# Slots and turns in float32r, square roots ahead of the first exp, another order

### What is the reference?

```python
x = L0_attn_a_x                                     # (16, 256, 128) float32
x = x + attn_a(layernorm(x))   # layer A: 16 heads of 8; q and k normalized per head, softmax, projection
x = x + ffn(layernorm(x))      # layer F: shared expert + top 2 of 8, silu(x w1) * (x w3), then w2
x = x + attn_b(layernorm(x))   # layer B: 16 heads of 8 with rotary tables; pairs of softmaxes, the second
                               #   weighted by -lambda; norm per head pair, projection
x = x + ffn(layernorm(x))      # layer H: the same feed-forward weights again
# in attn_a:
rms = sqrt(mean(q * q, axis=-1) + 1e-6); q = q / rms * qn_w      # the same for k
attn = softmax(q @ k.T / sqrt(8)); out = attn @ v
```

### What does the change do?

The query and key slots are now float32r tiles and are transposed with a float32r copy of the identity, written into PSUM seen as float32r; the maxima lie in the same query slots, so m_turn does the same. A new step, identity_copy on VectorE, makes the identity's copy. The numbers in PLAN are new for all layers, so that steps on each engine go in another order, with other banks and other fillers; in layer A, both sequences' roots come before the first exps.

```diff
@@ PLAN, layer A (sequence 0), (sequence 1)
-        "fill_q": ((0.60,), (15.74,)),
-        "fill_k": ((6.64,), (7.53,)),
+        "fill_q": ((0.60,), (16.50,)),
+        "identity_copy": ((6.39,), ()),
+        "fill_k": ((0.02,), (17.23,)),
...
-        "shifts": ((12.64,), (18.62,)),
+        "shifts": ((9.72,), (21.38,)),
...
-        "root": ((10.40, 10.69), (15.96, 17.96)),
+        "root": ((10.81, 11.27), (15.06, 15.73)),
...
-        "bias": ((8.42,), (23.70,)),
+        "bias": ((15.00,), (29.44,)),
...
-        "exps": ((16.15, 17.05, 18.15, 19.05, 19.96, 20.86, 21.82, 22.72),
-                   (25.40, 26.30, 27.32, 28.49, 29.78, 30.69, 32.38, 33.28)),
+        "exps": ((17.22, 18.12, 19.03, 19.93, 20.84, 21.74, 22.65, 23.55),
+                   (26.12, 27.02, 27.93, 29.10, 30.00, 30.91, 32.04, 33.21)),
...
@@ IDLE: filler matmuls ahead of a step (name, layer, sequence, index)
-    ("x_turn", "A", 0, 0): 2, ("x_turn", "A", 1, 0): 2, ("project", "A", 1, 0): 4, ("k_turn", "A", 0, 0): 7,
-    ("k_turn", "A", 0, 1): 1, ("scores", "A", 0, 0): 1, ("q_turn", "A", 0, 1): 1, ("scores", "A", 0, 1): 1,
-    ("values", "A", 0, 0): 1, ("hid_turn", "F", 1, 4): 1, ("maxima", "B", 0, 1): 1, ("x_turn", "B", 1, 0): 3,
...
+    ("x_turn", "A", 0, 0): 11, ("project", "A", 0, 0): 1, ("x_turn", "A", 1, 0): 1, ("project", "A", 1, 0): 9,
+    ("k_turn", "A", 0, 0): 2, ("q_turn", "A", 0, 0): 3, ("scores", "A", 0, 0): 5, ("q_turn", "A", 0, 1): 4,
+    ("q_turn", "A", 1, 0): 1, ("values", "A", 1, 1): 1, ("maxima", "B", 0, 1): 2, ("x_turn", "B", 1, 0): 2,
...
@@ -387,7 +389,8 @@
         squares, sums = each("squares", [P, 2, SEQ]), each("sums", [P, 2, CHUNKS * HEADS])
         rms_root, over_root = each("rms_root", [P, 2, CHUNKS * HEADS]), each("over_root", [P, 2, CHUNKS * HEADS])
         rot = each("rot", [P, 2, 2, CHUNKS * DIM])
-        qs, ks = each("qs", [P, CHUNKS, HEADS * SLOT]), each("ks", [P, CHUNKS, HEADS * SLOT])
+        qs, ks = each("qs", [P, CHUNKS, HEADS * SLOT], F32R), each("ks", [P, CHUNKS, HEADS * SLOT], F32R)
+        identity_r = sb("identity_r", [P, P], F32R)
         qt, kt, qm = (each("qt", [P, GROUPS, SEQ], F32R), each("kt", [P, GROUPS, SEQ], F32R),
                       each("qm", [P, GROUPS, SEQ], F32R))
         v1 = {"A": each("v1_a", [P, CHUNKS, HEADS, SLOT]), "B": each("v1_b", [P, CHUNKS, PAIRS, SLOT])}
@@ -415,7 +418,7 @@
         slots_filled, v_filled = [sem(f"slots_filled{s}") for s in range(MINE)], [sem(f"v_filled{s}") for s in range(MINE)]
         dots_ready, lam_ready, lam_step, lam_set = sem("dots_ready"), sem("lam_ready"), sem("lam_step"), sem("lam_set")
         w_hi_ready, w_lo_ready, wo_ready = sem("w_hi_ready"), sem("w_lo_ready"), sem("wo_ready")
-        stored, warm_ready = sem("stored"), sem("warm_ready")
+        stored, warm_ready, identity_ready = sem("stored"), sem("warm_ready"), sem("identity_ready")
         warm = sb("warm", [P, 512], BF16)
 
 
@@ -537,22 +540,24 @@
                     for q in range(2):
                         for c in range(CHUNKS):
                             ins = pe.transpose(to[:, (2 * q + c) * P:(2 * q + c + 1) * P],
-                                               of[:, c, (2 * p + q) * P:(2 * p + q + 1) * P], identity)
+                                               of[:, c, (2 * p + q) * P:(2 * p + q + 1) * P], identity_r[:])
                     return ins
 
                 def k_turn(layer, s, p):
 
                     to = claim(("k_turn", layer, s, p))
+                    pe.wait_ge(identity_ready, 1)
                     pe.wait_ge(*shift_set.upto("A", s))
                     pe.wait_ge(*lo_sb.upto(layer, s, 1))
-                    turn(to, ks[s], p).then_inc(kt_mm.of(s), 1)
+                    turn(to.bitcast(F32R), ks[s], p).then_inc(kt_mm.of(s), 1)
 
                 def q_turn(layer, s, p):
 
                     to = claim(("q_turn", layer, s, p))
+                    pe.wait_ge(identity_ready, 1)
                     pe.wait_ge(*shift_set.upto("A", s))
                     pe.wait_ge(*lo_sb.upto(layer, s, 2))
-                    turn(to, qs[s], p).then_inc(qt_mm.of(s), 1)
+                    turn(to.bitcast(F32R), qs[s], p).then_inc(qt_mm.of(s), 1)
 
                 def maxima(layer, s, i):
 
@@ -572,7 +577,7 @@
 
                     to = claim(("m_turn", layer, s, p))
                     pe.wait_ge(*mx_sb.upto(layer, s, 4 * p + 4))
-                    turn(to, qs[s], p).then_inc(qm_mm.of(s), 1)
+                    turn(to.bitcast(F32R), qs[s], p).then_inc(qm_mm.of(s), 1)
 
                 def scores(layer, s, q):
 
@@ -794,7 +799,7 @@
 
                 def fill_k(layer, s, i):
 
-                    pool.memset(ks[s][:], 0.0).then_inc(slots_filled[s], 1)
+                    pool.memset(ks[s][:].bitcast(F32), 0.0).then_inc(slots_filled[s], 1)
 
                 def fill_v(layer, s, i):
 
@@ -827,7 +832,7 @@
                     of, to, slot = ((1, ks, 1), (0, qs, 2))[i]
                     pool.wait_ge(*hi_sb.upto(layer, s, i + 1))
                     pool.tensor_tensor(slots(to[s])[:, :, slot, :], qk[s][:, of, :].rearrange("p (h d) -> p h d", d=HD),
-                                       slots(to[s])[:, :, 0, :], ALU.subtract).then_inc(lo_sb.of(s), 1)
+                                       slots(to[s])[:, :, 0, :].bitcast(F32), ALU.subtract).then_inc(lo_sb.of(s), 1)
 
                 def rope(layer, s, i):
 
@@ -888,9 +893,14 @@
             def _(dve):
                 dve.memset(warm[:], 0.0).then_inc(warm_ready, 1)
 
+                def identity_copy(layer, s, i):
+
+                    dve.wait_ge(loaded["front"], 16)
+                    dve.tensor_copy(identity_r[:], identity).then_inc(identity_ready, 1)
+
                 def fill_q(layer, s, i):
 
-                    dve.memset(qs[s][:], 0.0).then_inc(slots_filled[s], 1)
+                    dve.memset(qs[s][:].bitcast(F32), 0.0).then_inc(slots_filled[s], 1)
 
                 def stats(layer, s, i):
                     if layer == "A":
@@ -1186,7 +1196,7 @@
 
                     dve.wait_ge(slots_filled[s], 2)
                     dve.tensor_copy(shifts(qs[s]), minus_bound[:].unsqueeze(2).broadcast_to([P, CHUNKS * HEADS, 1]))
-                    dve.memset(shifts(ks[s]), 1.0).then_inc(shift_set.of(s), 1)
+                    dve.memset(shifts(ks[s]).bitcast(F32), 1.0).then_inc(shift_set.of(s), 1)
 
                 def w_high(layer, n, i):
 
@@ -1211,7 +1221,8 @@
                          "rms": rms, "q_scale": q_scale, "split": split, "rope_sin": rope_sin,
                          "qt_keep": qt_keep, "max_keep": max_keep, "ot_keep": ot_keep, "tokens": tokens, "rope_sum": rope_sum,
                          "mean": mean, "residual": residual, "gates": gates_of, "hidden": hidden,
-                         "w_high": w_high, "scales": scales, "shifts": shift, "lam": lam, "fill_q": fill_q}
+                         "w_high": w_high, "scales": scales, "shifts": shift, "lam": lam, "fill_q": fill_q,
+                         "identity_copy": identity_copy}
                 for name, layer, s, i in order(steps):
                     steps[name](layer, s, i)
 
```

More of the change, by code:

```diff
@@ L53 @@
     "A": {
[L54 to L62, removed]
-        "fill_q": ((0.60,), (15.74,)),
-        "fill_k": ((6.64,), (7.53,)),
-        "scales": ((7.02,), ()),
@@ L78 @@
-        "v_keep": ((9.87,), (24.37,)),
-        "bias": ((8.42,), (23.70,)),
[L80 to L86, removed]
-        "exps": ((16.15, 17.05, 18.15, 19.05, 19.96, 20.86, 21.82, 22.72),
-                   (25.40, 26.30, 27.32, 28.49, 29.78, 30.69, 32.38, 33.28)),
@@ L89 @@
[L89 to L97, removed]
+        "stats": ((5.10,), (6.60,)),
@@ new lines @@
+        "aggregate": ((5.63,), (8.12,)),
+        "guard": ((6.32,), (8.79,)),
+        "rstd": ((6.55,), (9.25,)),
+        "norm": ((5.93,), (8.86,)),
+        "x_turn": ((6.51,), (9.44,)),
+        "xt_keep": ((6.93,), (11.00,)),
+        "project": ((7.41, 8.06), (11.84, 12.49)),
+        "qkv_keep": ((8.32, 9.25), (12.88, 13.35)),
+        "fill_q": ((0.60,), (16.50,)),
+        "identity_copy": ((6.39,), ()),
+        "fill_k": ((0.02,), (17.23,)),
+        "scales": ((7.02,), ()),
+        "shifts": ((9.72,), (21.38,)),
@@ new lines @@
+        "lam_exp": ((59.10,), ()),
+        "lam": ((61.98,), ()),
+        "square": ((9.83, 10.16), (13.94, 14.26)),
+        "sums": ((10.38, 10.69), (14.38, 14.70)),
+        "root": ((10.81, 11.27), (15.06, 15.73)),
+        "over": ((11.35, 11.61), (15.38, 16.24)),
+        "rms": ((11.87, 12.20), (17.15, 17.94)),
+        "q_scale": ((11.00,), (17.49,)),
+        "fill_v": ((7.20,), (15.67,)),
+        "split": ((12.54, 13.82), (20.69, 21.04)),
+        "lo": ((13.05, 14.33), (21.38, 22.06)),
@@ new lines @@
+        "v_keep": ((9.90,), (18.28,)),
+        "bias": ((15.00,), (29.44,)),
+        "w_high": ((19.04,), (22.74,)),
+        "w_low": ((24.24,), (26.84,)),
+        "k_turn": ((13.97, 14.21), (22.49, 23.32)),
```

(168 more changed lines are left out.)

### What does the profiler show before the change?

One profiled execution on the slowest core, in us unless ns is written; L12 is line 12 of the kernel. 1 busy time (PEld: TensorE's weight loads), 2 busy tenths in 40 slices (PEclk: granted clock), 3 DMA queues, 4 the chain that ended last, 5 costly groups with the idle time before them and its releaser, 6 DMA issues.

```text
span 141.6 us, 3289 instructions; the slowest of 8 cores (136.5 to 141.6 us)
## 1 busy us (share of the span) xinstructions
PE 126.7 (89%) x1115; PEld 93.7 (66%) x1115; DVE 104.4 (74%) x356; ACT 90.1 (64%) x202; POOL 44.5 (31%) x72
## 2 busy tenths in 40 slices
PE   6969945999999999999998789788699999999992
PEld 2325611456467999989885446534366699999991
DVE  3399957066548998899989991598763689889941
ACT  4023699767894887297724877761679868648750
POOL 8743222942050022025501322244514285220000
PEclk9999985569999999999999959999959999999999
DMA  3479800000000000000000000000000000000101
GB/s 124 123 219 203 283 22 0 5 0 0 5 0 0 7 0 0 2 5 0 0 0 5 2 0 0 0 5 0 0 0 9 0 5 0 0 0 5 38 1 37
DMA packets 1968, 3.91 MB, mean 28 GB/s; under 512 B 160, under 2 KB 1184, under 8 KB 1952
## 3 DMA queue, kind: packets, MB, share of 16 engines
q1 hardware_dynamic: 1664, 3.09, 7.9%
q10 hardware_dynamic: 288, 0.61, 1.5%
HBM read 3.44 MB, written 0.26 MB: 26 GB/s over the span
## 4 chain that ended last, share of the span: by engine, by line
PE 72%; ACT 11%; DVE 6%; DMA 4%; issue 4%; SPq 0%; DVEq 0%
PE psum L672 12%; PE psum L600 11%; PE psum L652 6%; PE psum L654 6%; PE psum L653 6%; PE psum L662 6%; ACT probs L746 6%; PE psum L587 5%; PE psum L539 5%; DMA x<-in_x 4%; PE psum L508 3%; PE psum L533 3%; DVE qs L981 2%; PE psum L611 2%; PE psum L630 2%
## 5 line engine op out<-in xcount | busy, mean ns | idle before, releaser
L746 ACT ACTIVATE probs<-psum 128x1024 f32<-128x1024 f32 x32 | 31.2, 1027 | 7.2 <-PE psum L587 7.0
L767 ACT ACTIVATE probs<-psum,half_gates 128x128 f32<-128x128 f32 x72 | 21.7, 375 | 7.7 <-PE psum L654 4.4
L652 PE MATMUL psum<-w_hi,x_hi 128*128 128x256 f32 x72 | 22.5, 312 | 0.0
L981 DVE TENSOR_REDUCE qs<-psum 128x4 fp32r<-128x1024 f32 x16 | 19.0, 1220 | 3.2 <-PE psum L567 3.2
L508 PE MATMUL psum<-warm 128*128 128x512 bf16 x51 | 17.7, 455 | 4.0 <-ACT probs L746 1.8
L1160 DVE SCALAR_TENSOR_TENSOR probs<-probs,half_squares,psum 128x128 f32<-128x128 f32 x72 | 20.9, 341 | 0.4
L672 PE MATMUL psum<-w,probs 128*128 128x128 f32 x144 | 20.2, 277 | 0.0
L654 PE MATMUL psum<-w_hi,x_lo 128*128 128x256 f32 x72 | 20.1, 280 | 0.0
L653 PE MATMUL psum<-w_lo,x_hi 128*128 128x256 f32 x72 | 20.1, 279 | 0.0
L809 POOL TENSOR_TENSOR rstd<-vare,minus_half 128x2 f32<-128x2 f32 x8 | 5.7, 709 | 41.5 <-DVE vare L913 41.5
L672 PEld LDWEIGHTS psum<-w,probs 128*128 128x128 f32 x144 | 17.9, 191 | 0.2
(11 more groups left out here) (119 smaller groups left out, 216.7 us busy)
## 6 DMA issues: line engine op xcount, KB each, us to landing
w<-in_w SPq DMA_DIRECT2D x3, 576.0 KB, 7.9
late<-in_late SPq DMA_DIRECT2D x1, 776.0 KB, 9.7
small<-in_small ACTq DMA_DIRECT2D x1, 344.0 KB, 5.5
front<-in_front ACTq DMA_DIRECT2D x1, 256.0 KB, 3.0
x<-in_x SPq DMA_DIRECT2D x2, 128.0 KB, 4.6
out<-x SPq DMA_DIRECT2D x2, 128.0 KB, 1.9
```

Of the source, the lines that this page charges most:

```text
L652: pe.matmul(to_c, x_hi_c, hi, start=True, stop=False)
L746: act.activation(probs[s][:, 2 * (g % 4):2 * (g % 4) + 2, :, :].rearrange("p j c s -> p (j c s)"), banks(("scores", layer, s, g // 2), g % ...
L767: ins = act.activation(to[:, c, :], of[:, c, :], ACT.Tanh, scale=half_gates[s][:, c, e:e + 1])
L981: dve.tensor_reduce(to.bitcast(F32R), banks(("maxima", layer, s, i // 2), i % 2).rearrange("p (r q t) -> p r q t", r=2, q=2), AX.X, ALU.ma ...
```

### How long did it take before?

| | |
|---|---|
| time, median of 3 | 143.79 us (143.78 to 144.07) |
| the profiled execution: its time | 143.44 us |
| its span, slowest core (7) | 141.6 us, mean granted clock 0.940 |
| cores 5 and 6 | 136.7 and 136.5 us, granted clock 0.985 |
| cores 0 to 4 | 139.5, 139.7, 140.2, 140.5, 141.6 us; 0.963, 0.963, 0.963, 0.949, 0.940 |
| PE busy (matmuls) | 126.7 us, 89% |
| DVE, ACT, POOL busy | 104.4 (74%), 90.1 (64%), 44.5 us (31%) |
| filler matmuls, line 508 | 51, busy 17.7 us |
| matmuls of the turns, line 539 | 80 in 20 turns, busy 13.3 us, 5.0% of the chain that ended last |

### What happened to the run time?

Run time went down by 3.5%.

The changed kernel took 138.24 us (median of 4, 138.14 to 138.32), the one before 143.78 us beside it: a ratio of 0.9645, 95% interval 0.9557 to 0.9733, so 5.5 us by the medians and 5.1 us by the ratio (138.7 us). The executions of the kernel before spread widely, from 141.3 to 145.7 us over all the calls of this study, and a ratio leaves out those in which one die was disturbed; medians of one call are given beside it.

A forecast was written before the change was run, and what follows sets the result against it. Where the change acts, the first attention layer was taken as a chain through TensorE and ScalarE, with TensorE saturated from about 33 to 72 us. Terms: -2.6 - 2.0 + 2.2 = -2.4 us, so 141.4 us, range 138.3 to 144.6.

The forecast's parts named there:

- The square roots ahead of the first exp: First attention layer, ScalarE: two table loads of 1.28 us each go; -2.56 us, nothing charged for roots before the first exp.
- The turns: Attention layers, TensorE: float32r transposes at 0.06 instead of 0.11 us save about 4 us; half counted, -2.0 us.
- Nine more fillers ahead of the first transpose: Kernel start, TensorE: 11 instead of 2 filler matmuls delay sequence 0 by 2.0 to 3.9 us; taken as +2.2.
- The new order elsewhere: Rest of the kernel: the changed order of steps was put at nothing.
- The granted clock: TensorE, differing between cores: one lower-level stretch more or fewer moves the end by more than a term; not summed.

### Why was the prediction wrong in its size?

The prediction had 141.4 us, 2.4 us of gain, with a range from 138.3 to 144.6. Measured were 138.24 us, 5.5 us of gain, just under the range; by the ratio it is 5.1 us and 138.7 us, just inside. The direction was right. The size was not: the clock was in no term of the sum, and the order of the steps was put at nothing.

The cores' traces split the time at three events: the first transpose on TensorE, and the ends of layers A (first sequence), F (second sequence) and H (second sequence).

| stretch | slowest core before, after | fastest core before, after |
|---|---|---|
| start to the first transpose | 6.96, 9.12 (+2.16) | 6.68, 7.53 (+0.85) |
| to the end of A | 30.48, 25.97 (-4.51) | 28.06, 25.94 (-2.12) |
| to the end of F | 36.18, 35.05 (-1.13) | 36.18, 35.03 (-1.15) |
| to the end of H | 65.31, 63.72 (-1.59) | 62.93, 62.49 (-0.44) |

**The main cause** is in the second row: layer A's first sequence became 4.5 us shorter on the slowest core, as its exps no longer stand apart by two table loads and TensorE no longer falls to the lower clock level there. With sequence 1's second root put back between the first sequence's exps, and the rest of the new order kept, this stretch took 28.9 us on the slowest core and the kernel 141.28 us, 3.0 more: two table loads of 1.28 us and the root of 0.32. On the other side, the kernel before lost time to TensorE's lower clock level there. With 13 fillers more in its idle stretches, and nothing else changed, no core was at the lower level in layer A, and the stretch took 28.06 to 28.59 us on all eight cores, table loads included, against 30.05 to 30.88 on six of them before. The kernel took 140.88 instead of 143.64 us (interval of the ratio up to 1.0021). So of the 4.5 us some 2.4 went with the lower clock and some 2.1 with removed work. This is an estimate, as the parts depend on each other: how little the two table loads were worth in the old order is told next.

**The square roots ahead of the first exp, -2.6 us: right in size, in the new order only.** There they are worth the 3.0 us above. But with the root ahead in the old order the kernel took 141.93 us, and with the float32r turns alone 141.85: no gain. The prediction charged nothing for the root having to be done before the first exp. In the old order that costs it all: the root waits 1.24 us for its sum, and the first exp starts 13.16 us behind the first transpose instead of 11.64; in the new order it is 10.99. TensorE then stands idle for 3.46 us and falls to the lower level. Fillers that hold the clock there don't bring the gain back either: 140.83 us, as with fillers and the table loads left in. The Trainium skill, "ScalarE: Activation LUTs", section "Table sets: the hidden batching unit", calls for this grouping of functions by their set; the trace agrees as to the loads. In its section "What ACT_TABLE_LOAD costs" it adds a drain of about 1.38 us to each load; here the load at 20.56 us began 0.02 us after the last exp had ended, and the measured 1.28 decides.

**The turns, -2.0 us: mis-sized.** With float32 turns in the new order the kernel took 138.29 us, so they gave 0.05 us by the medians. A turn of four fell from 0.44 to 0.36 us, not to the 0.24 that was read off a float32r matmul of 256 columns: 1.6 us of TensorE in all 20, not 4. The mean core is 1.2 us faster by them (134.8 against 136.0 us), but 7 of 32 cores fell to the lower clock for one stretch in layer B, which none did with the longer turns, and such a core ends at 136.4 us. What in the shorter turns lets the clock fall wasn't tried.

**Nine more fillers ahead of the first transpose, +2.2 us: right in size.** On the slowest core the first transpose came 2.16 us later. With 2 instead of 11 the changed kernel took 135.93 us, 2.3 less by the medians of two calls, and 1.4 less on the mean core (133.3 against 134.8). This is a loss that the change carries.

**"The new order elsewhere I put at nothing": this step failed.** From the end of A to the end of F the change is 1.1 us shorter on both cores, and the float32r turns have only 0.25 us of that (35.28 us with float32 turns, against 35.03). Which swaps of steps give the rest wasn't tried, so that stays open; one step of scores (8 matmuls, 0.5 us) has merely moved ahead of the end of A. From there to the end the new order by itself gave nothing at the full clock: with float32 turns it took 63.1 us against 62.9 before, and float32r turns brought 62.5.

**The granted clock: named as a risk, left out of the sum, and it came out on the good side.** In layer A it made up the 2.4 us above. In layer B and after, the slowest core before lost 2.4 us against a core at full clock (65.31, 62.93) with two stretches at the lower level, and after 1.2 us (63.72, 62.49) with one. Together that is some 3.6 us of the slowest core's 5.1, against 3.7 of removed work and 2.2 of added fillers. The prediction also said that one such stretch moves the end by more than any of its terms; one in layer B costs 1.25 us, less than each of them, while the longer one in layer A of the old order cost the 2.4. That the fastest core gained 2.8 us, near the 2.4 forecast, is luck: it lost 0.85 us at the start, not 2.2, and won 1.1 us from A to F that no term had. What keeps the clock up in layer B more often, its 30 fillers instead of 18 or the other order, wasn't tried.

In the new order layer A hardly needs the clock: without its 27 fillers there the lower level came back on every core, the stretch to the end of A grew from 25.97 to 26.3 to 26.5 us on seven of eight cores, and the kernel took 137.78 us, no more than with them. The Trainium skill, "TensorE: Matmul & The Clock Gate", section "What's actually happening", has two levels that follow how busy the engine was, and the rows of the old order with the root ahead show both: after the idle stretch of 3.46 us two scores steps took 0.80 us each, at the full clock 0.51.

### What carries over to other kernels?

Before a table switch is moved, ask when its operand is ready: the load that goes is only a gain if the function put ahead doesn't make the first of the others wait. Where the slowest of eight cores sets the time, read fastest and slowest core apart, and count from the first step that differs between them: a saving of work shows on the fastest, and can vanish on the slowest in one more stretch at the lower clock. Before a shorter stretch is booked as a gain, count its instructions, since a step may only have moved to the stretch before. Fillers ahead of a step on the chain cost time in full (nine of them 1.4 us on the mean core, 2.3 by the medians), and are worth it only if the clock that they hold is needed by what comes next.

### What did the runs show of the hardware?

A float32r transpose of 128x128 isn't half of a float32 one: 0.09 against 0.11 us from start to start, though a float32r matmul of 256 columns steps by 0.12. With float32r turns in place of float32 ones more cores fell to the lower clock in layer B: 7 of 32 against none in the new order, and in the old order all eight cores of the profiled execution against six. The cause wasn't isolated. A lower-clock stretch costs by what it falls on: 2.4 us in layer A of the old order, about 0.4 in layer A of the new one (without the fillers that held the clock), 1.25 in layer B.
